# Stacked second bias in fp32r, sums of dA as one fp32r pass of two parts, run 0's rows normalized by VectorE, and other slots

## What was changed

The weights of the experts are written twice into the 128 columns of cwq, so that after the transpose rows 0 to 63 and rows 64 to 127 hold the same. ScalarE rounds them to fp32r (weights_hi), VectorE puts the rest that the rounding left into rows 64 to 127 (weights_lo). b2 stands twice in the rows, split into b2_hi and b2_lo once at the start, and two fp32r matmuls replace the fp32 one, four blocks later. The rows of experts go out in one DMA instead of four. For the sums of dA three fp32r matmuls have 32 columns (16 of dA_hi, 16 of dA_lo) instead of three fp32 ones of 16; VectorE adds the two parts, and ScalarE's Exp reads the sum from SBUF. In run 0 VectorE normalizes the rows, from the mean and rstd, instead of ScalarE. The tables of slots are other ones, and the memset of cwq is gone.

```diff
 W1_CHUNK = 4
...
+RT = dict(rows_out=0, ffn_y=23, ffn_yT=24, store=35)
 ROUTER = {
-    "first": dict(stats=-20, moments=-18, rstd=-19, xn=-15, xnT=-12, xn_hi=-11, logits=-8, peak=-7, shifted=-9,
-             exp=-7, top=-3, rest=-2, top_probs=-4, cwq=-3, cwT=3, rows_out=1),
-    "alone": dict(stats=-19, moments=-17, rstd=-17, xn=-17, xnT=-14, xn_hi=-13, logits=-11, peak=-11, shifted=-8,
-             exp=-10, top=-7, rest=-6, top_probs=-7, cwq=-5, cwT=-2),
-    0: dict(stats=-19, moments=-17, rstd=-14, xn=-16, xnT=-14, xn_hi=-6, logits=-13, peak=-13, shifted=-12, exp=-11,
-       top=-11, rest=-7, top_probs=-6, cwq=-3, cwT=-1),
-    1: dict(stats=-16, moments=-16, rstd=-15, xn=-14, xnT=-12, xn_hi=-11, logits=-11, peak=-11, shifted=-11, exp=-9,
-       top=-9, rest=-8, top_probs=-5, cwq=-4, cwT=-4),
-    2: dict(stats=-29, moments=-29, rstd=-28, xn=-28, xnT=-25, xn_hi=-11, logits=-23, peak=-23, shifted=-22,
-       exp=-21, top=-9, rest=-9, top_probs=-8, cwq=-7, cwT=-5),
+    "first": dict(stats=-20, moments=-16, rstd=-17, xn=-15, xnT=-15, xn_hi=-11, logits=-7, peak=-4, shifted=-8,
+             exp=-2, top=-3, rest=-3, top_probs=-7, cwq=3, cwT=3, rows_out=3),
+    "alone": dict(stats=-17, moments=-17, rstd=-16, xn=-16, xnT=-14, xn_hi=-10, logits=-13, peak=-11, shifted=-15,
+             exp=-8, top=-8, rest=-5, top_probs=-7, cwq=-4, cwT=-1),
+    0: dict(stats=-19, moments=-18, rstd=-19, xn=-16, xnT=-14, xn_hi=-5, logits=-13, peak=-13, shifted=-11, exp=-11,
+       top=-11, rest=-11, top_probs=-6, cwq=-3, cwT=-1),
+    1: dict(stats=-28, moments=-19, rstd=-20, xn=-18, xnT=-13, xn_hi=-12, logits=-10, peak=-10, shifted=-7, exp=-9,
+       top=-8, rest=-8, top_probs=-5, cwq=-5, cwT=-4),
+    2: dict(stats=-29, moments=-29, rstd=-27, xn=-27, xnT=-26, xn_hi=-17, logits=-23, peak=-23, shifted=-21,
+       exp=-21, top=-15, rest=-11, top_probs=-8, cwq=-6, cwT=-5),
 }
 WARM_UP = 12
...
 SSM_FIRST, SSM_EVERY = 31, 30
 TILE_SLOTS = 4
-Z_AT, Z_BANK = [3, 4, 9, 6], "daac"
+Z_AT, Z_BANK = [3, 4, 7, 6], "daac"
 Z_ORDER = [0, 1, 3, 2]
-CHAN_AT, CHAN_BANK = [6, 10, 12, 13], "dcda"
+CHAN_AT, CHAN_BANK = [7, 10, 12, 13], "dcda"
 SEG_BANK = "cdac"
-MT = dict(stats=-6, moments=-6, rstd=-6, xn=-5, xnT=-1, xT_lo=-1, neg_abs=9, exp=10, softplus=10, time=10, sums=18,
-     taps=[1, 2, 2], conv_silu=4, seg_rhs=[12, 12, 16, 17], seg=[15, 18, 18, 19], decays=18, pre=21, mix=21,
+MT = dict(stats=-6, moments=-6, rstd=-6, xn=-4, xnT=-1, xT_lo=-1, neg_abs=7, exp=10, softplus=10, time=10, sums=18,
+     taps=[1, 2, 2], conv_silu=4, seg_rhs=[13, 17, 18, 18], seg=[17, 18, 18, 19], decays=18, pre=20, mix=21,
      main=23, y=23, state_dec=22, yT=27, rms=27, out=28)
 
 
-WT = dict(hi=[-15, -13, -13, -9, -9], lo=[-14, -12, -12, -8, -8], mixer=9, mixer_lo=10)
+WT = dict(hi=[-15, -13, -13, -9, -9], lo=[-14, -12, -12, -10, -8], b2=2, b2_lo=1, mixer=9, mixer_lo=11)
 LO_ENGINE = ["dve", "dve", "pool", "dve", "pool"]
+
...
+    step.update(weights_hi=step["cwT"] + 1, weights_lo=step["cwT"] + 2)
 EXP_SLOT = [run_start(r) + STEPS[r]["exp"] for r in range(len(RUNS))]
...
-    m.cwq = sb("cwq", [P, 2, TPB, 4, 32])
+    m.cwq = sb("cwq", [P, 2, TPB, 2, E])
...
-    m.dA_hi, m.dA_lo = sb("dA_hi", [P, TPB, NH], F32R), sb("dA_lo", [P, TPB, NH], F32R)
+    m.dA_parts = sb("dA_parts", [P, 2, TPB, NH], F32R)
+    m.dA_hi, m.dA_lo = m.dA_parts[:, 0, :, :], m.dA_parts[:, 1, :, :]
+    m.sums = sb("sums", [P, 3 * TPB * NH])
...
-        for q in range(EPB):
-            sp.dma_start(m.gate_rows[r % 2, q, :, :], m.weights[q * HE:q * HE + ROUTED, r % 2, :]
-                         ).then_inc(s["rows_out"], 16)
+        sp.dma_start(m.gate_rows[r % 2, :, :, :].rearrange("q j n -> (q j) n"), m.weights[0:E, r % 2, :]
+                     ).then_inc(s["rows_out"], 16)
...
+            sp.wait_ge(s["rows_out"], (r + 1) * 16)
...
-        if k == SHARED:
-            pe.wait_ge(*done(s["weights"], r))
-            nc.tensor.matmul(m.acc_ps[:, :], m.b2q, m.weights[:, r % 2, :], start=False, stop=False)
+        if k == B2_AT:
+            if r == 0:
+                pe.wait_ge(*done(s["b2_lo"], 0))
+            pe.wait_ge(*done(s["weights_lo"], r))
+            nc.tensor.matmul(m.acc_ps[:, :], m.b2_hi[:, :], m.weights_r[:, r % 2, :], start=False, stop=False)
+            nc.tensor.matmul(m.acc_ps[:, :], m.b2_lo[:, :], m.weights_r[:, r % 2, :], start=False, stop=False)
...
         if rel == MT["sums"]:
             bank_free("b", "sums", b)
-            pe.wait_ge(*done(s["dA"], b))
-            dA16 = m.dA[:, :, :].rearrange("p t h -> p (t h)")
-            for i, w in enumerate((m.upto, m.after, m.ones)):
-                last = nc.tensor.matmul(b_ps[:, i * TPB * NH:(i + 1) * TPB * NH], w[:, :], dA16,
+            pe.wait_ge(*done(s["dA_lo"], b))
+            if b == 0:
+                pe.wait_ge(*done(s["masks_r"], 0))
+            parts = m.dA_parts[:, :, :, :].rearrange("p u t h -> p (u t h)")
+            for i, w in enumerate((m.upto_r, m.after_r, m.ones_r)):
+                last = nc.tensor.matmul(b_ps[:, i * 2 * TPB * NH:(i + 1) * 2 * TPB * NH], w[:, :], parts,
                                         start=True, stop=True)
...
-        if rel == STEPS[r]["xn"]:
+        if rel == STEPS[r]["xn"] and r:
             act.wait_ge(*done(s["r_shift"], r))
             normalized(m.r_xn[:, r % 2, :, :], RUNS[r][1], m.r_rstd[:, r % 2, :], m.r_shift[:, r % 2, :], s["r_xn"])
...
+        if rel == STEPS[r]["weights_hi"]:
+            nc.scalar.activation(m.weights_r[:, r % 2, :], m.weights[:, r % 2, :], ACT.Copy
+                                 ).then_inc(s["weights_hi"], 1)
...
     def decays(b):
         nc.scalar.preload_act_table(ACT.Exp)
-        act.wait_ge(*done(s["b_ready"], nth_use("b", "sums", b)))
-        nc.scalar.activation(m.decay[:, :, :, :].rearrange("p i t h -> p (i t h)"),
-                             b_ps[:, 0:3 * TPB * NH], ACT.Exp).then_inc(s["b_read"], 1)
+        act.wait_ge(*done(s["b_read"], nth_use("b", "sums", b)))
+        nc.scalar.activation(m.decay[:, :, :, :].rearrange("p i t h -> p (i t h)"), m.sums[:, :], ACT.Exp
+                             ).then_inc(s["sums"], 1)
         session_exps(anchor(b) + MT["decays"])
...
         act.wait_ge(s["consts"], 4)
-        nc.scalar.activation(m.after_r[:, :], m.after[:, :], ACT.Copy).then_inc(s["after_r"], 1)
+        for o, mask in ((m.upto_r, m.upto), (m.ones_r, m.ones), (m.after_r, m.after)):
+            last = nc.scalar.activation(o[:, :], mask[:, :], ACT.Copy)
+        last.then_inc(s["masks_r"], 1)
...
+        if rel == STEPS[r]["xn"] and r == 0:
+            dve.wait_ge(*done(s["r_rstd"], r))
+            for t in range(TPB):
+                last = nc.vector.tensor_scalar(m.r_xn[:, p, t, :], x_of(b, t), m.r_moments[:, p, t, 0:1],
+                                               m.r_rstd[:, p, t:t + 1], ALU.subtract, ALU.mult)
+            last.then_inc(s["r_xn"], 1)
...
+        if rel == STEPS[r]["weights_lo"]:
+            dve.wait_ge(*done(s["weights_hi"], r))
+            nc.vector.tensor_tensor(m.weights_r[E:, p, :], m.weights[E:, p, :], m.weights_r[E:, p, :].bitcast(F32),
+                                    ALU.subtract).then_inc(s["weights_lo"], 1)
...
+        if rel == MT["sums"]:
+            dve.wait_ge(*done(s["b_ready"], nth_use("b", "sums", b)))
+            nc.vector.tensor_reduce(m.sums[:, :].rearrange("p (i c) -> p i c", i=3),
+                                    b_ps[:, 0:6 * TPB * NH].rearrange("p (i u c) -> p i c u", i=3, u=2), AX.X, ALU.add
+                                    ).then_inc(s["b_read"], 1)
...
                 last = nc.gpsimd.tensor_tensor(
-                    m.cwq[:, p, t, :, 0:E // 4], m.probs[:, p, t, :].rearrange("p (j q) -> p q j", q=4),
-                    m.top_inv[:, p, t:t + 1].unsqueeze(2).to_broadcast([P, 4, E // 4]), ALU.mult)
+                    m.cwq[:, p, t, :, :].rearrange("p u (q j) -> p u q j", q=EPB),
+                    m.probs[:, p, t, :].rearrange("p (j q) -> p q j", q=EPB).unsqueeze(1
+).to_broadcast([P, 2, EPB, ROUTED]),
+                    m.top_inv[:, p, t:t + 1].unsqueeze(2).unsqueeze(3).to_broadcast([P, 2, EPB, ROUTED]), ALU.mult)
             last.then_inc(s["cwq"], 1)
...
         if rel == MT["decays"] + 1:
-            pool.wait_ge(*done(s["b_read"], nth_use("b", "sums", b)))
+            pool.wait_ge(*done(s["sums"], b))
...
-    nc.gpsimd.memset(m.cwq[:, :, :, :, :], 0.0).then_inc(s["cwq_zeroed"], 1)
-    pool.wait_ge(s["cwq_zeroed"], 1)
...
+    b2 = f["b2"].reshape(ROUTED, EPB, D).transpose(1, 0, 2).reshape(E, D)
...
+        f["router_w"], np.concatenate([b2, b2], axis=0), f["W_out"].reshape(D, 2, P).transpose(2, 1, 0).reshape(P, 2 * D)], axis=1)
```

More of the change, by code:

```diff
@@ L51 @@
 LAG = 3
+B2_AT = SHARED + 4
 W1_CHUNK = 4
-RT = dict(rows_out=0, ffn_y=23, ffn_yT=24, store=33)
+RT = dict(rows_out=0, ffn_y=23, ffn_yT=24, store=35)
 ROUTER = {
```

(51 more changed lines are left out.)

## The program it belongs to

```python
def ffn(xf):                           # 64 experts of 32 hidden units, top 8; 2 shared MLPs of 256 hidden units
    probs = softmax(xf @ router_w + router_b)
    tw, ti = top_k(probs, 8); tw = tw / sum(tw)
    routed = sum over e of cw_e * (silu(xf @ w1[e] + b1[e]) @ w2[e] + b2[e])   # cw_e: tw where ti == e, else 0
    shared = sum over s of silu(xf @ sw1[s] + sb1[s]) @ sw2[s] + sb2[s]
    return routed + shared

def ssm(u):                            # 4 heads of 64, state of 128
    z, xBC, dt = split(u @ W_in.T)
    xBC = silu(causal_conv4(xBC) + conv_b); x, Bv, Cv = split(xBC)
    dt = softplus(dt + dt_bias); A = -exp(A_log)
    # per step: state = state * exp(dt*A) + dt * outer(x, Bv);  y = state @ Cv + D * x
    yg = y * silu(z)
    return (yg * rsqrt(mean(yg*yg) + eps) * norm_w) @ W_out.T

x = x + 0.5 * ffn(layernorm(x)); x = x + ssm(layernorm(x)); x = x + 0.5 * ffn(layernorm(x))
```

## Baseline

| | us |
|---|---|
| median of 3 runs | 737.17 |
| the profiled execution, its own time | 737.33 |
| its span | 735.6 |
| busy: TensorE, its weight loads, VectorE, ScalarE, GpSimd | 711.7, 478.3, 444.0, 456.1, 267.6 |
| TensorE busy from 100 to 700 us (600 us) | 588.97 |
| TensorE busy in the first 14 us, and from 14 to 20 us | 9.31, 3.29 |
| all matmuls of the bias (32 records of 592 ns) | 16.3 |
| chain that ended last: TensorE, GpSimd, VectorE, ScalarE | 79%, 9%, 5%, 4% |

### One profiled run, no edit

The page is one execution under the profiler, slowest core; times in us unless marked ns, Lnnn a source line. Parts: engine busy times, 40 slices in busy tenths (PEclk is TensorE's granted clock), DMA queues, the critical chain, the costliest instruction groups (busy, mean ns, idle before and its releaser), DMA issues.

```text
span 735.6 us, 9947 instructions
## 1 busy us (share of the span) xinstructions
PE 711.7 (97%) x3024; PEld 478.3 (65%) x3024; DVE 444.0 (60%) x1177; ACT 456.1 (62%) x833; POOL 267.6 (36%) x460
## 2 busy tenths in 40 slices
PE   6999999998999999989999999899999999999997
PEld 5566656775676667656766676567666756676664
DVE  3354576568476766674865766567667575673433
ACT  5556676667656765776577556855775578345642
POOL 4212153426251553263423542544335344331100
PEclk9999999999999999999999999999999999999999
DMA  7433323222233222331422233323122323333343
GB/s 294 136 116 132 107 93 127 69 95 94 78 104 101 79 94 79 115 111 54 130 79 87 87 104 97 115 72 108 64 95 78 109 95 106 105 115 100 128 160 97
DMA packets 41413, 77.37 MB, mean 105 GB/s; under 512 B 5520, under 2 KB 5648, under 8 KB 40976
## 3 DMA queue, kind: packets, MB, share of 16 engines
q1 hardware_dynamic: 41072, 76.44, 31.6%
q10 hardware_dynamic: 288, 0.29, 0.2%
HBM read 72.51 MB, written 4.19 MB: 104 GB/s over the span
## 4 chain that ended last, share of the span: by engine, by line
PE 79%; POOL 9%; DVE 5%; ACT 4%; issue 1%; DMA 1%; SPq 0%; POOLq 0%; DVEq 0%; ACTq 0%
PE acc_ps L389 31%; PE up_ps L376 8%; PE up_ps L375 8%; PE up_ps L377 8%; PE d_ps L511 4%; PE b_ps L357 3%; POOL seg_hi L960 2%; POOL seg_lo L962 2%; PE acc_ps L393 2%; PE b_ps L408 2%; PE a_ps L502 2%; PE a_ps L493 2%; PE d_ps L507 1%; ACT L595 1%; PE c_ps L477 1%
## 5 line engine op out<-in xcount | busy, mean ns | idle before, releaser
L389 PE MATMUL acc_ps<-hidden,w 128*128 128x512 f32 x640 | 326.1, 596 | 0.0
L704 DVE TENSOR_TENSOR hidden<-up_ps,gates 128x512 f32<-128x512 f32 x256 | 173.9, 686 | 195.8 <-ACT up_ps L543 176.7
L543 ACT ACTIVATE up_ps<-up_ps,small 128x512 f32<-128x512 f32 x256 | 166.7, 658 | 180.9 <-PE up_ps L377 180.3
L375 PE MATMUL up_ps<-xn_hi,w_hi 128*128 128x512 f32 x320 | 245.0, 766 | 2.8 <-ACT hidden L543 2.1
L376 PE MATMUL up_ps<-xn_lo,w_hi 128*128 128x512 f32 x320 | 126.5, 395 | 0.0
L389 PEld LDWEIGHTS acc_ps<-hidden,w 128*128 128x128 f32 x640 | 110.8, 191 | 24.0 <-issue 9.2
L377 PE MATMUL up_ps<-xn_hi,w_lo 128*128 128x512 f32 x320 | 126.2, 394 | 0.0
L375 PEld LDWEIGHTS up_ps<-xn_hi,w_hi 128*128 128x128 f32 x320 | 60.5, 189 | 79.1 <-issue 58.0
L376 PEld LDWEIGHTS up_ps<-xn_lo,w_hi 128*128 128x128 f32 x320 | 60.7, 190 | 70.5 <-issue 70.0
L377 PEld LDWEIGHTS up_ps<-xn_hi,w_lo 128*128 128x128 f32 x320 | 60.2, 188 | 14.4
L543 ACT ACTIVATE hidden<-up_ps,small 128x512 f32<-128x512 f32 x64 | 43.1, 687 | 26.5 <-PE up_ps L377 25.8
(11 more groups left out here) (184 smaller groups left out, 1087.5 us busy)
## 6 DMA issues: line engine op xcount, KB each, us to landing
gates<-gate_rows SPq DMA_DIRECT2D x256, 256.0 KB, 3.5
gate_rows<-weights SPq DMA_DIRECT2D x64, 32.0 KB, 1.7
out_x<-x_res SPq DMA_DIRECT2D x8, 256.0 KB, 3.6
x_res<-in_x SPq DMA_DIRECT2D x1, 1536.0 KB, 14.0
w<-in_w SPq DMA_DIRECT2D x1, 1280.0 KB, 10.4
gate_chan<-in_w SPq DMA_DIRECT2D x1, 1024.0 KB, 7.8
x_res<-in_x SPq DMA_DIRECT2D x2, 256.0 KB, 7.2
seg<-in_win SPq DMA_DIRECT2D x1, 386.0 KB, 10.8
```

The source lines that it names most:

```text
L375: nc.tensor.matmul(o, wh, m.xn_hi[:, r % 2, :], start=True, stop=False)
L389: nc.tensor.matmul(m.acc_ps[:, :], m.w2[:, k * P:(k + 1) * P], m.hidden[:, n % RING, :], start=k == 0, stop=k == BLOCKS - 1).then_inc(s["d ...
L543: nc.scalar.activation(o if is_routed(n) else m.hidden[:, n % RING, :], o, ACT.Silu, bias=m.small[:, C_B1 + block_of(n):C_B1 + block_of(n) ...
L704: nc.vector.tensor_tensor(m.hidden[:, n % RING, :], m.up_ps[n % UP_BANKS][:, :], m.gates[:, g % GATE_RING, :], ALU.mult).then_inc(s["gated ...
```

## Forecast, written ahead of the run

The prediction took TensorE, busy for 97% of the span, to set the time. Its terms summed as 737.2 - 6.1 - 2.4 - 1.0 - 4.0 + 0.5 = 724.2 us, 8 times in 10 within 718.5 to 731.0.

## On the chip

New time over old: 0.9782, so faster.

The changed kernel takes 721.25 us (median of 4 runs, 721.16 to 721.33) against 737.34 us for the kernel before, timed beside it: ratio 0.9782, 95% interval 0.9765 to 0.9799, so 16.1 us less. The profiled execution has a span of 719.4 us; before it was 735.6 us.

What follows compares the result with a forecast made beforehand.

Steps and rivals of the forecast that it cites:

- The bias: Second bias matmul on TensorE: two fp32r matmuls cost 0.48 us instead of 0.86 us, saving 6.1 us over 16 runs.
- The sums: Sums of dA on TensorE: six fp32 passes become three fp32r ones, saving 0.3 us in each of 8 batches, 2.4 us.
- The start: Wait for r_xn at the start: VectorE delivers rows about 1.5 us sooner, but GpSimd's weight split limits the saving to 1 us.
- The waits: TensorE's later waits for r_xn (4.5 us) and cwq (4.1 us): new slots save 4 us of both together.
- new ones: New waits on the longer chains (sums over VectorE, weights in two steps): 0.5 us given back.
- a shorter stream of TensorE shortens the kernel: TensorE, busy 97%, sets the time; shortening its stream between start and last block shortens the kernel, added copies staying hidden.
- The other side: Rearranged slots make TensorE wait for seg_rhs or VectorE's sum, 2 us in each of 8 batches: about 740 us; slower 0.05.

Runs made afterwards that it cites:

- run 0: Not a follow-up run: the one of the kernel's own 16 runs that stands at its start, where the gates are waited for; it has no kernel time of its own.

## Afterwards

### Why the prediction was right

The prediction said 724.2 us (718.5 to 731.0), made of 6.1 us for the bias, 2.4 us for the sums of dA, 1.0 us for run 0's start and 4.0 us for waits, less 0.5 us for new ones. The kernel took 721.25 us, 16.1 us less than the 737.34 us before. The direction and the range held, and the argument that a shorter stream of TensorE shortens the kernel held for three quarters of the largest single operation; several of its steps did not hold, and the errors partly cancel.

**The main cause.** The largest single part is the new slots: set into the kernel before, without any new operation, they take it from 737.01 to 729.58 us, 7.4 us. By the distances between the ends of TensorE's matmuls, the transposes of cwq (the experts' weights) take 4.6 us less there, the matmuls with seg_hi (GpSimd's products of dA and the mask) 3.1 us, those that read dx_after (GpSimd's input of the state) 2.2 us, those with W_out 1.1 us; the transposes of r_xn (the normalized rows) take 2.2 us more, and run 0's start is 1.7 us slower. Which of the slot numbers do this was tried for two of them only (below). The new operations bring the other 8.3 us in those slots: the two fp32r matmuls for the bias 4.7 us (725.98 us with the fp32 matmul put back), one DMA for the rows of weights instead of four 2.2 us (723.47 us with four), VectorE's normalization of run 0 0.8 us (722.07 us with ScalarE's), the fp32r sums nothing (720.99 us with the old sums). That sums to 7.4 or 7.7 us, as the sums are taken at -0.3 or at nothing. The 0.6 to 0.9 us that are left are about as much as the kernel before differed from one set of runs to the next (737.01 to 737.79 us), so it is open whether these parts do anything together. In the old slots the new operations bring only 3.7 us (733.81 against 737.52 us, with runs in two groups 2.4 us apart), as TensorE then waits 6.7 us for cwq instead of 4.1 us and takes 2.0 us more for the matmuls with seg_hi: the operations and the slots need each other.

**The bias, 6.1 us predicted.** As matmul time right: 13.7 us became 7.4 us. As kernel time 4.7 us. In four places the bias stands ahead of transposes that wait for ScalarE's r_xn, and there the 0.39 us saved lengthened the wait (5.5 us in all, 3.9 us with the fp32 bias back). That ScalarE's and VectorE's added copies are hidden was right: with the fp32 bias the time was 725.91 us without them and 725.98 us with them.

**The sums, 2.4 us predicted.** This step failed. The matmul time fell by 2.7 us, and the kernel gained nothing. Behind the sums TensorE refills PSUM bank c once ScalarE, after a 1.28 us table load, has read it, and ScalarE's work there follows an up matmul ahead of the sums, not the sums; 0.33 us less matmul became 0.37 us more wait in each of 8 batches. The step took every microsecond of a 97% busy engine for one of the kernel's.

**The start, 1.0 us predicted for rows that VectorE delivers 1.5 us sooner.** Right in kind and near in size: with the normalization back on ScalarE the kernel took 0.8 us more, TensorE waited 1.3 us longer for the rows and 0.6 us less for GpSimd's split of them, and the first block ended 1.03 us later. What the prediction left out is the single DMA, 2.2 us and the largest of the operations that it doesn't price: issuing four took 1.73 us against 0.54 us, in a stretch where TensorE waits for the gates; with four, that wait was 1.9 instead of 1.2 us, and a granted clock of 0.50 from 30 to 32 us followed it. These 3 us count against the new slots alone, which lose 1.7 us at the start. From the kernel before to the changed one the start as a whole gained 1.5 us, 0.4 us of it from the first bias (run 0's thirteenth block ends at 43.6 instead of 45.1 us).

**The waits, 4.0 us predicted for r_xn and cwq by their new slots.** Too small, and the reason wrong. The tables alone brought 7.4 us. The prediction took the waits for r_xn to end where five slots instead of two stand between xn, the step that normalizes the rows, and xnT, their transposes. The ROUTER table has a line for each class of runs (every third run is of one class). The class whose distance grew to five slots is not one that had waited. Another class had its distance cut from three slots to one, and its four waits grew from 0.8 to 1.6 us each. Only the four waits of 0.7 us of the third class went; there xn and xnT kept their slots, and rstd came five slots earlier. Outside the start the listed waits for r_xn went from 4.5 to 5.5 us. The wait for cwq went, but not because cwq stands a slot ahead of its transpose: that number alone changed nothing (737.42 against 737.52 us). GpSimd had four products of 1.04 us to make ahead of top_probs and cwq. With the second tile's pair behind them the kernel gained 2.4 us (734.65 against 737.01 us), partly from cwq, partly from rstd, which GpSimd also reached sooner. The rest of that wait for cwq was one for bank b, freed by ScalarE's copy of r_xT; in the changed kernel the transposes ahead of that copy stand a slot earlier and the copy is done 2 us before TensorE needs the bank. Some of this time was not gained but moved, into the longer waits for r_xn just ahead. The waits for dx_after (1.2 us listed) and for VectorE's gate_chan on bank c (1.9 us listed) went too, and the prediction hadn't counted them.

**The other side**, new waits of 2 us in each batch, did not come: the new waits in c_ps and a_ps are 2.5 us in the list and don't outweigh the rest.

So the total came within 3 us by luck in part, as the terms were off both ways: 1.4 us too much for the bias and 2.4 us for the sums, against 2.2 us for the DMA and 3.9 us for the slots that it lacked.

### What to carry to other kernels

On an engine that is 97% busy, a saved microsecond counts only as far as the next wait that another engine ends: look behind each shortened instruction for the first such wait (here a table load behind the sums, r_xn behind the bias) before multiplying by the count. When steps are placed in slots, read what the late engine did just before the late step; if it was working, change the order: here a slot number that changed no order changed nothing, and one that did brought 2.4 us. And when a wait is taken away, look for the second one that stood behind it, and for one ahead of it that grew.

### What the runs showed of the hardware

An fp32 pass of 512 columns added 0.43 us from end to end and an fp32r one 0.23 us, from the matmuls of the bias (32 passes in 13.7 us before, 32 in 7.4 us after). An fp32 matmul is two passes, so it costs as much as 3.7 fp32r ones of the same shape. A pass of 16 fp32 columns and one of 32 fp32r columns added the same 0.11 us, so that the sums, from six passes to three, went from 0.57 to 0.24 us in each batch. A wait of TensorE at the start that grew from 1.2 to 1.9 us cost 2.2 us of time: 0.7 us itself, and most of the rest by a granted clock of 0.50 in the 2 us that followed.
